# Residual base plus gate times bias: by DMA instead of two GpSimd passes

## What was changed

Gate times bias is computed once in the setup for g = 1, 2, 3 and one partition of it is put into the DRAM tensor `gate_bias`. In each later block the SyncE queue fills `x_of[g]` from it by a broadcast load (`load_bias`), and GpSimd issues a DMA that adds the previous `x` from SBUF (`add_base`). The order of SyncE's transfers around it is changed accordingly, and `add_base` is called at `norm_sums` where `copy_with_bias` was called at `norm_rows`. `wait_before` waits for the block before, and not at all in block 0.

```diff
+            def put_bias(n, gs):
+                sp.wait_ge(bias_made, n)
+                for g in gs:
+                    sp.dma_start(gate_bias[g - 1:g, :], x_of[g][0:1, :]).then_inc(bias_put, 16)
+                    sp.sem_inc(bias_in[g].sem, 16)
+                sp.wait_ge(bias_put, 16 * n)
+            def load_bias(g, blk):
+                if g < 3:
+                    sp.wait_ge(xn_made[g + 1].sem, blk * B)
+                    sp.sem_inc(stepped, 1)
+                    sp.wait_ge(base_in[g + 1].sem, blk * 16)
+                else:
+                    sp.wait_ge(x_out.sem, blk * 16 + 16)
+                sp.dma_start(x_of[g][:, :], bc(gate_bias[g - 1:g, :], P, B * D)).then_inc(bias_in[g].sem, 16)
             def load_x(blk):
-                wait_before(sp, copied[1], blk, B - 1)
                 wait_before(sp, xn_made[1], blk, B - 1)
+                sp.sem_inc(stepped, 1)
+                wait_before(sp, base_in[1], blk, 15)
...
+            put_bias(1, (1,))
             load_decays(0)
...
+            put_bias(3, (2, 3))
             load_x(1)
             load_decays(1)
+            load_bias(1, 1)
             load_x(2)
-            load_rope(1)
-            load_decays(2)
-            with sp.Fori(2, NBLK - 1) as i:
-                load_x(i + 1)
-                load_rope(i)
-                store(i - 2)
-                load_decays(i + 1)
+            def middle(blk):
+                if not isinstance(blk, int) or blk > 1:
+                    load_bias(3, blk - 1)
+                load_rope(blk)
+                load_decays(blk + 1)
+                load_bias(2, blk)
+                load_bias(1, blk + 1)
+            middle(1)
+            load_x(3)
+            store(0)
+            with sp.Fori(2, NBLK - 2) as i:
+                middle(i)
+                load_x(i + 2)
+                store(i - 1)
...
-            def copy_with_bias(g, blk):
-                pool.wait_ge(*x_done[g](blk, B - 1))
-                if g < 3:
-                    wait_before(pool, copied[g + 1], blk, B - 1)
-                    wait_before(pool, xn_made[g + 1], blk, B - 1)
-                else:
-                    pool.wait_ge(x_out.sem, blk * 16 + 16)
-                pool.tensor_tensor(v3(x_of[g], B), v3(gate_bc[g], B), bc(out_bias[:, g - 1:g, :], P, B, D),
-                                   ALU.mult).then_inc(copied[g].sem, B // 2)
-                pool.wait_ge(*copied[g](blk, B // 2 - 1))
-                pool.tensor_tensor(x_of[g][:, :], x_of[g][:, :], x_in_of[g][:, :], ALU.add
-                                   ).then_inc(copied[g].sem, B // 2)
+            def setup_of(y):
+                for k in range(SETUP_SLOTS[y]):
+                    if y == 0 and k == SETUP_SLOTS[y] - 1:
+                        pool.wait_ge(set_dve, SET_REP1 + 4 + 16)
+                        bias_of(2)
+                        bias_of(3)
+                    yield
+            def bias_of(g):
+                pool.tensor_tensor(v3(x_of[g], B), v3(gate_bc[g], B), bc(out_bias[:, g - 1:g, :], P, B, D),
+                                   ALU.mult).then_inc(bias_made, 1)
+            def add_base(g, blk):
+                pool.wait_ge(*bias_in[g](blk, 15))
+                pool.sem_inc(stepped, 1)
+                pool.wait_ge(*x_done[g](blk, B - 1))
+                pool.sem_inc(stepped, 1)
+                pool.dma_start(x_of[g][:, :], x_in_of[g][:, :], accum_op=ALU.add).then_inc(base_in[g].sem, 16)
...
-                    if following and k == FFN_SLOTS.index("norm_rows"):
-                        copy_with_bias(*following)
+                    if following and k == FFN_SLOTS.index("norm_sums"):
+                        add_base(*following)
```

More of the change, by code:

```diff
@@ L273, in program @@
         pool_sq = one("pool_sq")
+        stepped = one("stepped")
         set_dve = one("set_dve")
@@ L284, in program @@
         x_done.append(Signal(ctx, nc, "x4_done", B, start=B))
-        copied = [None] + [signal(f"x{g}_copied", B) for g in (1, 2, 3)]
+        bias_in = [None] + [signal(f"x{g}_bias_in", 16) for g in (1, 2, 3)]
+        base_in = [None] + [signal(f"x{g}_base_in", 16) for g in (1, 2, 3)]
+        bias_made = one("bias_made")
+        bias_put = one("bias_put")
         xn_made = [signal(f"xn{g}_made", B) for g in range(4)]
@@ L381, in program @@
         outf_raw = [signal(f"outf_raw{y}", 2) for y in range(2)]
-        res_made = [signal(f"res_made{g}", 1) for g in range(4)]
         def bc(ap, *shape):
@@ L428, in walk @@
             alone(ffn(1, NBLK - 1, None))
+        gate_bias = nc.dram_tensor("gate_bias", [3, B * D], F32, kind="Internal").ap()
         decays = nc.dram_tensor("decays", [P, 2 * P], F32, kind="Internal").ap()
@@ L502, in _ @@
             sp.dma_start(ffn_w[1][:, :], dram["ffn_w1"]).then_inc(loaded["ffn1"], 16)
+            put_bias(3, (2, 3))
             load_x(1)
             load_decays(1)
+            load_bias(1, 1)
             load_x(2)
-            load_rope(1)
-            load_decays(2)
-            with sp.Fori(2, NBLK - 1) as i:
-                load_x(i + 1)
-                load_rope(i)
-                store(i - 2)
-                load_decays(i + 1)
+            def middle(blk):
[12 more added lines that the diff above has]
+                store(i - 1)
+            middle(NBLK - 2)
+            store(NBLK - 3)
+            load_bias(3, NBLK - 2)
             load_rope(NBLK - 1)
-            for blk in range(NBLK - 3, NBLK):
-                store(blk)
+            load_bias(2, NBLK - 1)
+            store(NBLK - 2)
+            load_bias(3, NBLK - 1)
+            store(NBLK - 1)
             sp.wait_ge(x_out.sem, 16 * NBLK + 16)
@@ L631, in attn0 @@
                     yield
-            def copy_with_bias(g, blk):
-                pool.wait_ge(*x_done[g](blk, B - 1))
-                if g < 3:
-                    wait_before(pool, copied[g + 1], blk, B - 1)
-                    wait_before(pool, xn_made[g + 1], blk, B - 1)
-                else:
-                    pool.wait_ge(x_out.sem, blk * 16 + 16)
-                pool.tensor_tensor(v3(x_of[g], B), v3(gate_bc[g], B), bc(out_bias[:, g - 1:g, :], P, B, D),
-                                   ALU.mult).then_inc(copied[g].sem, B // 2)
-                pool.wait_ge(*copied[g](blk, B // 2 - 1))
-                pool.tensor_tensor(x_of[g][:, :], x_of[g][:, :], x_in_of[g][:, :], ALU.add
-                                   ).then_inc(copied[g].sem, B // 2)
+            def setup_of(y):
[11 more added lines that the diff above has]
+                pool.sem_inc(stepped, 1)
+                pool.wait_ge(*x_done[g](blk, B - 1))
+                pool.sem_inc(stepped, 1)
+                pool.dma_start(x_of[g][:, :], x_in_of[g][:, :], accum_op=ALU.add).then_inc(base_in[g].sem, 16)
             def attn1(blk):
-                copy_with_bias(2, blk)
+                add_base(2, blk)
                 for _ in range(len(AHEAD1)):
@@ L655, in ffn @@
                 for k in part:
-                    if following and k == FFN_SLOTS.index("norm_rows"):
-                        copy_with_bias(*following)
+                    if following and k == FFN_SLOTS.index("norm_sums"):
+                        add_base(*following)
                     yield
-            walk(pool, attn0, ffn, attn1, copy_with_bias)
+            pool.wait_ge(set_dve, SET_ALL)
+            bias_of(1)
+            walk(pool, attn0, ffn, attn1, add_base, setup_of)
         @block.scalar
@@ L1172, in attn1 @@
                     if r == 0:
-                        dve.wait_ge(*copied[2](blk, B - 1))
+                        dve.wait_ge(*base_in[2](blk, 15))
                     residual(2, blk, A[3], slice(0, D), r, 1, res_a[:, :], c)
@@ L1263, in ffn @@
                             if n == 0:
-                                dve.wait_ge(*copied[g](blk, B - 1))
+                                dve.wait_ge(*base_in[g](blk, 15))
                             residual(g, blk, F[n], slice(0, 2 * D), 2 * n, 2, res_f[n][:, :], c)
```

## The program it belongs to

```python
h = layernorm(x) * (1 + ca) + sa
x = x + ga * attn(h)          # layer 0: a Mamba-2 scan; layer 1: linear attention with output bias bo
h = layernorm(x) * (1 + cb) + sb
x = x + gb * ffn(h)           # top-2 of 8 experts, shared expert, up_w/up_b, core_w/core_b
```

## The kernel as it stood

| What | Value |
|---|---|
| Time, median of 3 | 1957.52 us (1955.28 to 1958.95) |
| The profiled execution | 1960.38 us, its span 1958.7 us, granted clock 0.923 |
| Busy PE / PEld / DVE / ACT / POOL | 1630.5 / 1169.2 / 1306.5 / 735.2 / 329.9 us |
| Chain that ended last, by engine | PE 50%, DVE 28%, issue 10%, ACT 9%, POOL 2% |
| GpSimd passes L643 and L646 | 24 each, 59.2 and 58.0 us in all |
| DVE L1011 into area_s (128x512) | mean 749 ns, x64 |
| DVE L1084 | min 424, median 424, max 2466 ns, x32 |
| DVE L982 with ygq (128x256) | min 424, median 425, max 428 ns, x32 |
| DMA over the span | 50.26 MB, mean 26 GB/s |

### One profiled run, no edit

The page is one execution under the profiler, slowest core; times in us unless marked ns, Lnnn a source line. Parts: engine busy times, 40 slices in busy tenths (PEclk is TensorE's granted clock), DMA queues, the critical chain, the costliest instruction groups (busy, mean ns, idle before and its releaser), DMA issues.

```text
span 1958.7 us, 29423 instructions
## 1 busy us (share of the span) xinstructions
PE 1630.5 (83%) x10188; PEld 1169.2 (60%) x10188; DVE 1306.5 (67%) x3448; ACT 735.2 (38%) x1278; POOL 329.9 (17%) x379
## 2 busy tenths in 40 slices
PE   4676966697998889897998889897998889898868
PEld 4463654466665666566665666666665666565646
DVE  4774784368866787668866787658865787645542
ACT  0314411262343624452443624352343624334332
POOL 1131240003300232003400232003300232000000
PEclk8787997699999999998998999989998899998979
DMA  5120100001000110001000110001000110000000
GB/s 221 35 100 11 52 17 1 11 2 52 17 12 13 30 39 12 11 6 49 17 12 13 30 39 12 3 11 52 17 12 13 30 39 1 3 10 1 1 11 12
DMA packets 63790, 50.26 MB, mean 26 GB/s; under 512 B 4098, under 2 KB 62484, under 8 KB 62868
## 3 DMA queue, kind: packets, MB, share of 16 engines
q1 hardware_dynamic: 63636, 48.20, 7.7%
HBM read 42.95 MB, written 5.24 MB: 25 GB/s over the span
## 4 chain that ended last, share of the span: by engine, by line
PE 50%; DVE 28%; issue 10%; ACT 9%; POOL 2%; DMA 0%; DVEq 0%; SPq 0%; ACTq 0%; POOLq 0%
PE F L1562 9%; PE F L1586 8%; PE A L1345 7%; PE F L1345 3%; PE F L1605 3%; DVE area_s L1032 3%; PE A L1431 2%; PE A L1496 2%; DVE xs L1090 2%; PE A L1505 2%; PE A L1487 2%; DVE xd L1011 2%; ACT hT L687 2%; ACT u_ring L818 1%; PE F L1618 1%
## 5 line engine op out<-in xcount | busy, mean ns | idle before, releaser
L1586 PEld LDWEIGHTS F<-ffn_w,u_ring 128*128 128x128 f32 x2688 | 348.1, 200 | 95.7 <-issue 61.9
L1586 PE MATMUL F<-ffn_w,u_ring 128*128 128x128 f32 x2688 | 370.4, 287 | 20.2 <-DVE rt L1187 13.3
L1562 PE MATMUL F<-gl,ffn_w 128*128 128x512 f32 x672 | 347.1, 643 | 33.8 <-ACT u_ring L818 21.0
L818 ACT ACTIVATE u_ring<-F,ffn_c 128x512 f32<-128x512 f32 x336 | 224.6, 689 | 191.3 <-PE F L1562 188.7
L1562 PEld LDWEIGHTS F<-gl,ffn_w 128*128 128x128 f32 x672 | 121.8, 203 | 161.8 <-issue 93.6
L1237 DVE SCALAR_TENSOR_TENSOR fo<-F,gates,fo 128x128 f32<-128x128 f32 x448 | 125.6, 342 | 80.6 <-PE F L1586 77.8
L1345 PE MATMUL A<-hT,w_in 128*128 128x128 f32 (+1 forms) x704 | 159.1, 377 | 0.0
L577 POOL TENSOR_TENSOR area_v<-tails,ones 128x12 f32<-128x12 f32 x48 | 15.0, 312 | 719.0 <-ACT hT L687 709.1
L1345 PEld LDWEIGHTS A<-hT,w_in 128*128 128x128 f32 x704 | 100.6, 203 | 37.3 <-issue 37.2
L643 POOL TENSOR_TENSOR x<-gate_bc,out_bias 128x1024 f32<-128x1024 f32 x24 | 59.2, 2468 | 276.4 <-DVE x L982 227.1
L1345 PE MATMUL A<-lin_w,hT 128*128 128x512 f32 (+1 forms) x256 | 91.0, 498 | 16.6 <-DVE ygq L1162 16.2
(11 more groups left out here) (244 smaller groups left out, 3016.8 us busy)
## 6 DMA issues: line engine op xcount, KB each, us to landing
area_v<-decays SPq DMA_DIRECT2D x24, 512.0 KB, 3.7
eb<-decays SPq DMA_DIRECT2D x64, 128.0 KB, 3.0
ffn_w<-in_ffn_w SPq DMA_DIRECT2D x2, 3208.0 KB, 16.5
x<-in_x SPq DMA_DIRECT2D x8, 512.0 KB, 4.3
ygq<-decays SPq DMA_DIRECT2D x8, 512.0 KB, 4.2
out<-x SPq DMA_DIRECT2D x8, 512.0 KB, 3.1
xs<-in_wmod SPq DMA_DIRECT2D x1, 1536.0 KB, 8.2
ffn_w<-in_wmod SPq DMA_DIRECT2D x1, 1536.0 KB, 15.4
```

What stands on the lines that cost most here:

```text
L818: act.activation(u[j % RING][:, :], F[j % 2][:, :], ACT.Gelu, bias=ffn_c[y][:, col:col + 1]).then_inc(u_made[y].sem, 1)
L1562: pe.matmul(F[j % 2][:, :], w[:, c0:c0 + P], gl[:, :], start=True, stop=True).then_inc(hid_raw[y].sem, 1)
L1586: last = pe.matmul(F[2 + n % 2][:, t], u[j % RING][:, t], w[:, c0:c0 + L], start=(j == js[0]), stop=(j == js[-1] and not shared))
```

## A guess before measuring

The prediction saw no single engine as the bound: the chain of waits passes between TensorE, VectorE and ScalarE. It summed 1957.5 - 27 (17 + 10) + 1 for transfers to about 1931 us, range 1908 to 1951 us.

## Timing with the edit

Faster: a run takes 2.3% less time than it did.

| Kernel | Median us (range, runs) | Ratio to before, 95% interval | Span of the profiled run |
|---|---|---|---|
| before | 1958.24 (1955.28 to 1959.63, 4) | 1 | 1958.7 us |
| after | 1912.46 (1910.85 to 1913.84, 4) | 0.9766 (0.975 to 0.9781) | 1909.8 us |

The account below looks back on a forecast made before the run.

Parts of the forecast that it names:

- VectorE's stretched time is where the passes cost: VectorE operations touching only SBUF stretch during GpSimd passes: 52.6 us of stretching, of which perhaps 48 us disappears.
- four groups: VectorE groups meeting the passes, means 1142, 1091, 869, 817 ns against 749, 680, 424, about 424 undisturbed: 52.6 us stretching.
- The half in the convolution: L1011 and L1090, wholly on the chain, ScalarE and TensorE waiting: 70% of about 24 us, 17 us saved.
- the 2.51 us before an expert matmul: After L1090's stretch in the convolution, the next expert matmul was read as standing idle 2.51 us behind ScalarE.
- The other half: Stretching beside long expert matmuls that don't wait at once: 40% of 24 us, 10 us saved.
- the 27 us: Total gain forecast from less VectorE stretching: 17 us in the convolution and 10 us beside long expert matmuls.
- The added transfers: 21 broadcast loads and 24 accumulating transfers of 512 KB, result needed much later: 0 to 3 us, mostly in setup.
- the way to a slower kernel: Issuing holds GpSimd or traffic delays decay loads, 5 us in eight blocks, gain halved: 1984 us; slower overall 0.09.

Follow-up runs that it names:

- with one pass: Kernel after, with x3's bias still loaded by DMA but the old x added by one GpSimd pass at norm_rows instead of the accumulating DMA: 1923.91 us, ratio 0.9828.

## Afterwards

### Why the prediction was right, and where its sizes were off

**The main cause.** GpSimd's passes, 2.35 us long where nothing holds them, shut VectorE's operations out. Where the pair for x3 met the convolution, an operation grew from 0.68 to 2.83 us (L1090) and two in a row from 1.53 to 3.62 us (L1011), and the block grew by 5.7 us on average, six times: 34.2 of the 48.9 us between the profiled spans. With that pair alone back in place the kernel took 1942.0 us instead of 1912.5. The old kernel with the pairs for x3 and x1 kept on GpSimd, but called a little earlier, took 1925.8 us instead of 1957.9, and none of its convolution operations was stretched.

The Trainium skill's page "SBUF — State Buffer" (section "Who interferes with whom") says that a VectorE instruction with two SBUF inputs contends with a GpSimd instruction that reads SBUF, and that one with at most one such input, outside the two-port performance modes, doesn't. The traces agree: L1090, with both inputs in SBUF, ended 0.54 us after the pass (at 670.48 and 669.94 us in block 3). L956, the norm's statistics with one input, kept its 1.40 us for four beside a pass of the old kernel with earlier calls. L934 of the norm has one SBUF input as well and was held for a whole pass, 2.25 us instead of 0.17; by the same rule it then ran in one of the two-port modes, which no run here shows by itself.

**That VectorE's stretched time is where the passes cost.** Right. About 48 us of it was forecast to go, in four groups (L1011 and L1090 of the convolution, L1083 and L1084 of the residual), and these lost 45.2 us. VectorE as a whole lost 51.7 us. One group was misread: L1083 was counted as 12.6 us above about 424 ns, and lost 7.6 us, as one operation a block still takes 1.03 us, in block 3 beside another operation of GpSimd, the state update, which stays.

**The half in the convolution: forecast 70% of 24 us, 17 us.** This is the term that was mis-sized: it brought 34.2 us. All of the stretching was on the path, not 70%: 4.24 us in each of six blocks, 25.4 us. TensorE's clock came on top, and the sum had no term for it. Behind VectorE's delay TensorE idled for 3.37 us in block 3, the granted clock over the step was 0.91 against 0.95, and the 24 matmuls behind took 0.9 us more, on the path. In the six blocks they took 0.7 to 1.9 us more. The forecast had read the wrong row for this: the 2.51 us before an expert matmul, which stands there with or without a pass (2.52 us after).

**The other half, at the residual of attention 0: forecast 10 us.** Too large for the blocks in the middle, where the passes for x2, put back alone, cost nothing that shows, with expert matmuls queued beside them. Put back, those passes cost 3.5 us behind block 1 and 3.4 us at the end, of which 2.4 lie in a norm and not at the residual, and 4.2 us in the whole time. So of the two terms of the 27 us one was half of what the runs gave and the other more than twice as much. The two errors partly offset each other, which was luck.

**What the sum left out: the end.** From the last root of block 7 (the last operation of GpSimd's in attention 0) on, the kernel before took 9.8 us longer. The four groups don't show it, as its two longest operations are single ones of the norm. In the last block's norm a 128x4 operation (L934) took 2.25 us instead of 0.17 beside the pass for x2, and another did in the norm behind it beside the pass for x3. The windows of before and of after, from that first operation to the next rotary operation (L1116, after the change L1164), with the granted clock as the third figure from the end:

```profile
1772.30:1800.87 28.57, 23.27 (x93) 13.58 (x92) 13.36 (x58) 13.10 (x24) 2.22 (x1) 0.76 0.00 1
```

```profile
1732.95:1754.96 22.01, 18.20 (x93) 10.89 (x94) 11.29 (x57) 13.34 (x24) 0.00 (x0) 1.00 0.11 22
```

Of these 6.56 us, 2.1 are the stretched operation. The other 4.5 go with a granted clock of 0.76 against 1.00, the same 93 matmuls taking 23.27 instead of 18.20 us. With the passes for x2 alone put back, the stretch was the same 2.25 us, but the clock there was 0.93 and the window 24.44 us. So what kept the clock down so long in the kernel before is not settled by these runs.

**The added transfers: forecast 0 to 3 us.** No cost of them shows. The stretch from a block's first decayed state to its last root, with most decay loads in it, is 59.60 us in block 3 before and after, and what lies outside the stretches named so far took 1243.2 us before and 1241.8 after. That remainder varied from 1236.5 to 1247.1 us over the six kernels, so a cost of 3 us could hide in it. The transfers and their landing in the kernel after (KB each, median us):

```profile
x<-x POOLq DMA_DIRECT2D x24, 512.0 KB, 4.7
x<-gate_bias SPq DMA_DIRECT2D x21, 512.0 KB, 3.6
```

GpSimd is held for 0.87 us by the issue of each and not for 4.9 us, so the way to a slower kernel that was named (the issue holding GpSimd, or delayed decay loads, 5 us a block) didn't occur. Whole sum: 27 us were forecast, 45.8 came, and the time, 1912.5 us, fell near the lower end of the range of 1908 to 1951 us.

**What the DMAs are worth.** By the run of the old kernel with earlier passes, 32.1 of the 45.8 us need no DMA at all: the diff also moves the work from norm_rows to norm_sums, and the place is the larger part. The remaining 13.7 us are what the rest of the diff added, the passes taken off GpSimd and the transfers together. Of these, 3.5 lie behind block 1 and 5.8 in the end part, where earlier passes still met the norms. Another 5.3 us lie in the remainder, where four blocks took 61.2 us from the first decayed state to the last root instead of the usual 59.6; why is not shown.

### What to carry to other kernels

An engine with 2% of the chain can still cost 2% of the time, through another engine's stretched instructions: compare the mean of each group with its minimum, and look up what ran beside the long ones. Before work is moved to DMA, try another place for it, where VectorE is idle or reads PSUM. And price a stall that leaves TensorE idle by more than its length, as the matmuls behind it may run at a lower clock.

### What the runs showed of the hardware that was not expected

- The exclusion takes no heed of size: an operation on 128x4 numbers (L934) took 2.25 us beside a pass of 2.35 us, and 0.17 us without it. It works both ways, too: the pass that began at 667.12 us, while VectorE was at work on L1013, took 2.82 us instead of 2.35.
- The issue of an accumulating DMA, 0.85 us on GpSimd, did not stretch VectorE. Timeline of the kernel after, at the last one:

```profile
1837.14 0.85 POOL L693 DMA_DIRECT2D x<-x  x1 [105.05 <-DMA x<-gate_bias]
1837.16 0.16 DVE L988 TENSOR_TENSOR rtmp<-rtmp,var_e 128x4 f32<-128x4 f32 x1
1837.35 0.16 DVE L989 SCALAR_TENSOR_TENSOR rstd<-rtmp,rstd 128x4 f32<-128x4 f32 x1
```

- Two passes in a row cost more than twice one, 5.3 us against 2.4 us a block, and the difference goes with TensorE's clock. In the blocks where TensorE had idled 1.33 us or less the 24 matmuls behind took 2.84 us. In those where it had idled 2.81 to 4.90 us (three of six with one pass, all six with two) they took 3.31 to 4.77 us.
- The granted clock can also fall where it costs little. In block 3 of the kernel after it was 0.50 from 658.71 to 662.07 us, just before the transposes, and the step took 34.1 us, against 33.8 us in blocks 2 and 6, where the clock was full there.
